# A four-layer graph network on eight cores: one fixed order of 621 steps replaced by another

## The chip, the cores and the metric

The kernel runs on the 8 cores of one Trainium2 chip. The time is that of the slowest core, in device microseconds. The cores don't exchange data: each handles 4 of the 32 graphs.

## The reference, cut to what matters

A graph has 256 nodes with 256 features each. Four layers follow on each other, all driven by the same matrix `adj` (0 or 1, int32):

```python
# L0: transformer layer
nx = ln(x); q, k, v = nx @ wq + bq, nx @ wk + bk, nx @ wv + bv         # 8 heads of 32
attn = softmax(q k^T / sqrt(32) + where(adj > 0, 0.1 * adj, -inf))
x1 = x + (attn v) @ wo + bo
x = x1 + gelu(ln(x1) @ w1 + b1) @ w2 + b2                              # 256 -> 1024 -> 256
# L1: attention with a mask, 8 heads, then LayerNorm of (h + x)
# L2: attention with one head of 256, then LayerNorm of (x + out @ Wo + bo)
# L3: per label d = 1..4 the mean over neighbours, then a gate unit
agg = einsum(mask_d / (count_d + eps), hid); out = relu(agg @ Wd^T + bd)
r = sigmoid(out @ Wri + hid @ Wrh); z = sigmoid(out @ Wzi + hid @ Wzh)
n = tanh(out @ Wni + r * (hid @ Wnh)); out = ln((1 - z) * n + z * hid)
```

## The kernel before

**Tiles.** A core works on two graphs at once, called slots 0 and 1, and does so twice (turn 0 and turn 1). A 256x256 matrix lies as two row blocks of 128 partitions, so most tiles are 128x512. The two slots run shifted against each other: while one is in attention the other is in its MLP or in a later layer.

**Precision.** Matmuls take their operands split into a high and a low part (`tTh`/`tTl`, `WH`/`WL`, `kh`/`kl`), and three products (L1255 high by high, L1257 with the low weights, L1262 with the low activations) make one. The high part comes from ScalarE or GpSimd, the low part mostly from VectorE as a difference, so a matmul group waits first for ScalarE and last for VectorE.

**The order.** The work is cut into named steps, such as `("qk", 1, 0)` for the projections q and k of slot 1 in layer 0. One list, `STEPS`, holds all of them in a fixed order. Each engine's program walks that list and executes the steps that it has a part in; `Tally` counts what lies behind and so gives each semaphore wait its number. The list therefore sets the order within each engine (the DMA queue on SP and GpSimd's included), and semaphores alone hold the engines together. An engine does nothing out of order: what stands behind a waiting instruction waits too.

```python
            walk(e, t, {"load_adj": load_adj, "load_x": load_x, "store": store, "load_cols": load_cols, "load_ln": load_ln,
                        "load_first": load_first, "load_second": load_second, "load_ring": load_ring, "split": split,
                        "fold2": fold2})
```

**Steps that the text below names.**
- `stats`, `centre`, `norm`, `turn`, `turn_low` are a LayerNorm and the transposes behind it. `stats` is L1009 (sums, VectorE), L1013 (aggregate), L1016 (a 128x2 `tensor_scalar` that adds epsilon) and then L615 on GpSimd (power -0.5); `centre` is L1033, `norm` L1043, the transposes are L1360 on TensorE, their copies L779 on ScalarE and L1050 on VectorE. The kinds `in`, `mid`, `l1`, `l2`, `fin` say which LayerNorm.
- `qk`, `qk_low`, `v`: projections; ScalarE writes `qh`, `kh` (L796) and `V` (L779), VectorE the low parts (L1059).
- `pair` (L1395, scores of two heads on TensorE), `score` (L1071 on VectorE adds the mask `nb` and takes the maximum; L809 on ScalarE is the exponential), `turn_p` (transposes of the probabilities, L1408, copied by L779), `pv` (L1425), `recip` (L1078, L1081), `heads` (L1090), `heads_low` (L1096), `proj`.
- `keeps` (L991 a reduction of `nb`, L994 a 128x2 `tensor_scalar`): whether a row has a neighbour, for the one-headed layer.
- `split` (GpSimd, L606 and L609, some with L603 ahead): a weight matrix is made into its high and low part. On SP the same step refills a two-buffer ring of raw weights when GpSimd is done with it.
- `spread` (L1552 on TensorE, copy L779 on ScalarE): counts of the last layer. Its copy goes into the ring's buffer, and so waits for every split.
- `residual` (L667, GpSimd), `prep_edge`, `prep_zero`, `prep_mask`, `prep_bias` (mask `nb` from `adj`), `gains` (L919 to L929, small constants), `gates`, `cand`, `turn_back`, `store` (the end of the last layer).

## Time and profile before

| | us |
|---|---|
| median of 3 runs | 375.32 (372.09 to 385.95) |
| the profiled execution | 373.84 |
| its span, slowest core (core 0) | 372.1 |
| fastest core of that execution (core 7) | 367.6 |
| TensorE busy, core 0 | 330.2 (89% of the span) |
| VectorE / ScalarE / GpSimd busy | 245.6 / 206.4 / 153.6 |

The 1.74 us between the span and the execution's own time lie outside the span. Busy TensorE time is time in which a matmul is under way, at whatever clock the throttle grants; a stretch at half clock shows as busy. The difference of 41.9 us between the span and TensorE's busy time is where another order could save something, apart from the clock.

### The profile page before, as it was taken

What the parts mean: (1) busy time and instruction counts of PE and PEld (TensorE: products, weight loads), DVE (VectorE), ACT (ScalarE), POOL (GpSimd) and SP (SyncE); (2) the same over time, 40 slices, a digit from 0 to 9 for tenths busy, and PEclk for the clock granted to TensorE, in tenths of its full rate; (3) what the DMA queues carried; (4) which work ended last, traced back from release to release, by engine and by line L of the source; (5) the groups of instructions that cost most, each with busy time, mean ns of one, the idle gap of its engine ahead of it and who ended that gap; (6) DMA issues with size and microseconds to landing.
All of it is one profiled execution on the core that took longest, in us unless ns stands there. A gap on an engine that the chain in (4) does not pass through costs nothing. (4 is left out here: it accounts for less than half of the span.)

```text
span 372.1 us, 7497 instructions; the slowest of 8 cores (367.6 to 372.1 us)
## 1 busy us (share of the span) xinstructions
PE 330.2 (89%) x2766; PEld 293.8 (79%) x2766; DVE 245.6 (66%) x705; ACT 206.4 (55%) x532; POOL 153.6 (41%) x184
## 2 busy tenths in 40 slices
PE   2898899999988989997999989998999898999980
PEld 2777778879866879986779968886987577999980
DVE  3876845483586578578768486656366769867545
ACT  2478778578666640366630477967768753213130
POOL 4266968304787114653114653300250201315742
PEclk9969999999996899999989999998999999999997
DMA  7921220231222010001000000000000000000001
GB/s 169 329 98 29 58 66 21 58 92 52 59 85 86 1 30 0 2 2 29 3 26 4 30 0 3 29 3 2 0 2 1 2 2 0 2 1 3 2 0 56
DMA packets 7764, 13.34 MB, mean 36 GB/s; under 512 B 816, under 2 KB 3888, under 8 KB 7600
## 3 DMA queue, kind: packets, MB, share of 16 engines
q1 hardware_dynamic: 7728, 12.87, 11.6%
q8 instruction: 22, 0.36, 0.4%
q14 instruction: 14, 0.11, 0.1%
HBM read 11.81 MB, written 1.05 MB: 35 GB/s over the span
## 5 line engine op out<-in xcount | busy, mean ns | idle before, releaser
L809 ACT ACTIVATE S<-S,nmax 128x256 f32<-128x256 f32 x128 | 63.6, 499 | 12.8 <-DVE nmax L1071 12.7
L615 POOL TENSOR_TENSOR rstd<-rstd,power 128x2 f32<-128x2 f32 x20 | 16.0, 798 | 104.3 <-DVE rstd L1016 104.1
L1071 DVE CUSTOM_DVE_ANT_0 S<-bank,nb 128x256 f32<-128x256 f32 x128 | 47.4, 418 | 13.8 <-PE bank L1395 13.6
L779 ACT ACTIVATE PT<-bank 128x512 f32<-128x512 f32 x66 | 39.1, 592 | 26.8 <-PE bank L1408 18.1
L1408 PE MATMUL bank<-ident,S 128*128 128x128 f32 x256 | 43.3, 294 | 9.8 <-ACT PT L779 9.5
L1255 PE MATMUL bank<-tTh,WH 128*128 128x256 f32 x176 | 46.4, 295 | 2.5 <-ACT tTh L779 2.4
L1113 DVE TENSOR_TENSOR hl<-hf,hh 128x512 fp32r<-128x512 f32 x31 | 25.0, 810 | 32.2 <-POOL hh L672 32.2
L1257 PE MATMUL bank<-tTh,WL 128*128 128x256 f32 x176 | 45.0, 287 | 0.0
L1408 PEld LDWEIGHTS bank<-ident,S 128*128 128x128 f32 x256 | 30.2, 148 | 17.1 <-ACT PT L779 14.1
L672 POOL TENSOR_SCALAR hh<-hf 128x512 fp32r<-128x512 f32 x31 | 20.7, 668 | 55.0 <-PE bank L1262 20.7
L1255 PEld LDWEIGHTS bank<-tTh,WH 128*128 128x128 f32 x176 | 34.1, 194 | 4.4 <-ACT tTh L779 3.8
L1257 PEld LDWEIGHTS bank<-tTh,WL 128*128 128x128 f32 x176 | 34.2, 194 | 0.0
L1262 PE MATMUL bank<-tTl,WH 128*128 128x256 f32 x176 | 28.9, 288 | 0.0
L1395 PE MATMUL bank<-kh,qh 32*128 32x256 f32 x128 | 21.9, 339 | 3.6 <-DVE kl L1059 2.3
L1262 PEld LDWEIGHTS bank<-tTl,WH 128*128 128x128 f32 x176 | 24.8, 195 | 0.0
L809 ACT ACTIVATION_READ_ACCUMULATOR S<-S,nmax 128x1 f32 x128 | 24.2, 189 | 0.0
L609 POOL TENSOR_TENSOR WL<-rc,WH 128x512 fp32r<-128x512 f32 x18 | 23.5, 1306 | 1.5
L779 ACT ACTIVATE tTh<-bank 128x512 fp32r<-128x512 f32 x21 | 12.5, 597 | 17.9 <-PE bank L1360 17.8
L1360 PE MATMUL bank<-ident,nx 128*128 128x128 f32 x64 | 13.1, 316 | 10.3 <-DVE nx L1043 10.3
L1395 PEld LDWEIGHTS bank<-kh,qh 32*128 32x128 f32 x128 | 12.5, 191 | 12.1 <-issue 6.1
L1255 PE MATMUL bank<-WH,tTh 128*128 128x256 f32 x72 | 20.4, 313 | 1.1 <-ACT tTh L779 1.1
L1255 PE MATMUL bank<-hh,WH 128*128 128x256 f32 x84 | 21.3, 287 | 0.0
(240 smaller groups left out, 920.2 us busy)
## 6 DMA issues: line engine op xcount, KB each, us to landing
rc<-weights SPq DMA_DIRECT2D x22, 256.0 KB, 2.7
rowv<-rows SPq DMA_DIRECT2D x1, 1536.0 KB, 13.0
xin<-x SPq DMA_DIRECT2D x4, 256.0 KB, 2.9
adjb<-adj SPq DMA_DIRECT2D x4, 256.0 KB, 3.8
out<-res_y SPq DMA_DIRECT2D x4, 256.0 KB, 2.1
S<-weights SPq DMA_DIRECT2D x3, 256.0 KB, 6.3
hf<-weights SPq DMA_DIRECT2D x1, 512.0 KB, 12.4
res_y<-weights SPq DMA_DIRECT2D x1, 512.0 KB, 13.1
```

The costliest lines, as they stand in the source:

```text
L609: e.tensor_tensor(lo, part, f32(hi), ALU.subtract).then_inc(split_lo, 1)
L615: e.tensor_tensor(rstd[:, s, :], rstd[:, s, :], power[:, :], ALU.pow).then_inc(rstd_ok, 1)
L672: e.tensor_scalar(half_hi(t)[:, slot, :], half_f(t)[:, slot, :], 1.0, 0.0, ALU.mult, ALU.add).then_inc(done, 1)
L779: e.activation(dst, src, ACT.Copy).then_inc(done, 1)
L809: e.activation(S[:, h % SLOTS, r, :], S[:, h % SLOTS, r, :], ACT.Exp, bias=nmax[:, h % SLOTS, r:r + 1], scale=-1.0, accum_out=rsum[:, r, h ...
L1071: e.tensor_tensor_reduce(S[:, h % SLOTS, r, :], halved(h % 2)[:, r, :], nbias[s][a][:, r, :], 1.0, 3.3e38, ALU.add, ALU.min, nmax[:, h % S ...
L1113: tt(half_lo(t)[:, slot, :], half_f(t)[:, slot, :], f32(half_hi(t)[:, slot, :]), ALU.subtract).then_inc(done, 1)
L1255: e.matmul(dst, lh, rh, start=first and n == 0, stop=False, skip_group_check=True)
L1257: e.matmul(dst, *other, start=False, stop=False, skip_group_check=True)
L1262: ins = e.matmul(dst, *low, start=False, stop=last and n == len(terms) - 1, skip_group_check=True)
L1395: ins = e.matmul(halved(one % 2)[:, r, :], left[p:p + HD, s, c, r * P:r * P + P], right[p:p + HD, s, c, :], start=n == 0, stop=n == 2)
L1408: ins = e.transpose(halved(2)[:, k, r * P:r * P + P], S[:, h % SLOTS, r, k * P:k * P + P], ident[:, :])
```

## The change

The 621 steps are the same, and every function behind them is the same; only the list `STEPS` is written in another order. The order comes from a planner in which GpSimd is taken to hold up VectorE operations while it works on SBUF; before, small VectorE operations were excepted from that, and now they are not. No number of the planner is in the program. Of the list, one line before and after:

```diff
-    ("keeps", 1), ("recip_turn", 0, 1), ("pv", 0, 1, 7), ("heads", 0, 1), ("pair", 1, 1, 0), ("keeps", 0),
...
+    ("turn_p", 0, 1, 2), ("keeps", 0), ("up", 1, 0), ("up", 1, 1), ("turn_p", 0, 1, 3), ("up", 1, 2), ("down", 1, 0),
...
+    ("pair", 0, 1, 3), ("split", "wd", 3), ("down", 1, 3), ("keeps", 1), ("mlp_sum", 1), ("turn_p", 0, 1, 5),
```

**First place: VectorE at the start of the kernel**, up to the first scores. Before (`xin` is the graph, `halves`, `bias` and `PT<-ones,colv` belong to `gains`):

```order
L929 TENSOR_SCALAR PT<-ones,colv 128x128 x2
L1050 TENSOR_TENSOR tTl<-bank,tTh 128x512
L980 TENSOR_SCALAR nb<-adjb 128x512
L935 SCALAR_TENSOR_TENSOR WL<-S,WH 128x512
L1009 BN_STATS st<-xin 128x6 x2
L1013 BN_AGGR mv<-st 128x2 x2
L1016 TENSOR_SCALAR rstd<-mv 128x2
L1059 SCALAR_TENSOR_TENSOR ql<-bank,bias,qh 128x256 x2
L1059 SCALAR_TENSOR_TENSOR kl<-bank,colv,kh 128x256 x2
L942 TENSOR_TENSOR WL<-PT,WH 128x512
L947 TENSOR_TENSOR rowv<-bank,rowv 128x256
L1071 ISA S,nmax<-bank,nb 128x256
```

The same place in the changed kernel:

```order
L1050 TENSOR_TENSOR tTl<-bank,tTh 128x512
L1009 BN_STATS st<-xin 128x6 x2
L1013 BN_AGGR mv<-st 128x2 x2
L1016 TENSOR_SCALAR rstd<-mv 128x2
...
L929 TENSOR_SCALAR PT<-ones,colv 128x128 x2
L1059 SCALAR_TENSOR_TENSOR ql<-bank,bias,qh 128x256 x2
L1059 SCALAR_TENSOR_TENSOR kl<-bank,colv,kh 128x256 x2
L942 TENSOR_TENSOR WL<-PT,WH 128x512
L947 TENSOR_TENSOR rowv<-bank,rowv 128x256
L985 TENSOR_SCALAR nb<-adjb 128x512
L1071 ISA S,nmax<-bank,nb 128x256
```

The statistics of slot 1's graph and the mask (L980, now ahead of this piece) no longer stand between the transposes and the low parts of q and k; the constants of `gains` do instead, and one `prep_zero` (L985) stands ahead of the first score. On SP the loads of this stretch now stand in the order x0, ln, adj0, q0, k0, cols, v0, x1, o0, rows, w1, adj1, ring.

**Second place: VectorE in layer 1 of slot 0**, first turn. Before:

```order
L1059 SCALAR_TENSOR_TENSOR kl<-bank,colv,kh 128x256 x2
L1078 RECIPROCAL rec<-rsum 128x16
L1081 COPY nx<-rec 128x512
L991 TENSOR_REDUCE keep<-nb 128x2
L994 TENSOR_SCALAR keep<-keep 128x2
L1090 TENSOR_TENSOR nx<-bank,nx 128x512
L991 TENSOR_REDUCE keep<-nb 128x2
L994 TENSOR_SCALAR keep<-keep 128x2
L1096 TENSOR_TENSOR tTl<-nx,tTh 128x512
L1071 ISA S,nmax<-bank,nb 128x256
```

After:

```order
L1059 SCALAR_TENSOR_TENSOR kl<-bank,colv,kh 128x256 x2
L1078 RECIPROCAL rec<-rsum 128x16
L1081 COPY nx<-rec 128x512
L1090 TENSOR_TENSOR nx<-bank,nx 128x512
L1096 TENSOR_TENSOR tTl<-nx,tTh 128x512
L1071 ISA S,nmax<-bank,nb 128x256
```

Both `keeps` have moved ahead, into the MLP of slot 1. Around the same place the last weight splits move behind: of the six of the gate unit, `ri`, `zi`, `nh` and `ni` now stand later on GpSimd, behind the residuals of that stage, and with them their refills on SP; the load of the next graph's `adj` stands later on SP.

**Third place: ScalarE at the start of the second turn of slot 1** (`V<-bank` is the value projection's eviction, which follows `v`'s matmuls on TensorE). Before:

```order
L887 ACTIVATE hf<-bank,bias 128x256 x4
L779 ACTIVATE tTh<-nx 128x512
L796 ACTIVATE qh<-bank,bias 128x256 x2
L796 ACTIVATE kh<-bank,colv 128x256 x2
L779 ACTIVATE V<-bank 128x512
L895 ACTIVATE res_y<-hf,colv 128x256 x2
L809 ACTIVATE S,rsum<-S,nmax 128x256 x4
```

After:

```order
L887 ACTIVATE hf<-bank,bias 128x256 x4
L796 ACTIVATE qh<-bank,bias 128x256 x2
L796 ACTIVATE kh<-bank,colv 128x256 x2
L779 ACTIVATE tTh<-nx 128x512
L895 ACTIVATE res_y<-hf,colv 128x256 x2
L809 ACTIVATE S,rsum<-S,nmax 128x256 x4
L779 ACTIVATE PT<-bank 128x512 x2
L809 ACTIVATE S,rsum<-S,nmax 128x256 x2
L779 ACTIVATE V<-bank 128x512
```

`v` of slot 1 stood between the projections q, k and the first `pair`; now it stands behind `turn_back` of slot 1, after two `pair` steps.

In the stage where the first turn of slot 0 ends (the LayerNorm `fin`), `stats` of `fin` now stands ahead of `score(0,0,3)` on VectorE, and `centre` and `norm` of `fin` ahead of `a2` of slot 1. From the last MLP on, the order is the same but for a few neighbours.

## Rows read from the trace of the kernel before

**Rows 1.** The head of the page: span, and busy time of each engine (part 1).
```profile
span 372.1 us, 7497 instructions; the slowest of 8 cores (367.6 to 372.1 us)
PE 330.2 (89%) x2766; PEld 293.8 (79%) x2766; DVE 245.6 (66%) x705; ACT 206.4 (55%) x532; POOL 153.6 (41%) x184
```

**Rows 2.** Instructions of one line: ns min/median/max, first to last start in us.
```profile
L1013 DVE BATCH_NORM_AGGREGATE mv<-st x40: 160/174/184, 4.5 to 367.3; 128x2 f32<-128x6 f32 x40
...
L1016 DVE TENSOR_SCALAR rstd<-mv x20: 169/169/515, 5.0 to 367.5; 128x2 f32<-128x2 f32 x20
...
L994 DVE TENSOR_SCALAR keep<-keep x4: 171/296/564, 106.3 to 273.7; 128x2 f32<-128x2 f32 x4
```

**Rows 3.** Timeline of VectorE and GpSimd, 44 to 47 us: start, duration in us.
```profile
44.02 0.62 POOL L606 TENSOR_SCALAR WH<-rc 128x512 fp32r<-128x512 f32 x1
44.72 1.27 POOL L609 TENSOR_TENSOR WL<-rc,WH 128x512 fp32r<-128x512 f32 x1
45.06 0.41 DVE L1013 BATCH_NORM_AGGREGATE mv<-st 128x2 f32<-128x6 f32 x2
45.50 0.52 DVE L1016 TENSOR_SCALAR rstd<-mv 128x2 f32<-128x2 f32 x1
46.10 0.87 POOL L615 TENSOR_TENSOR rstd<-rstd,power 128x2 f32<-128x2 f32 x1
```

**Rows 4.** Timeline, 14 to 20 us; in brackets the idle before and its releaser.
```profile
14.74 0.75 DVE L1009 BATCH_NORM_STATS2 st<-xin 128x6 f32<-128x256 f32 x2
15.37 0.84 ACT L796 ACTIVATE kh<-bank,colv 128x256 fp32r<-128x256 f32 x2 [0.51 <-PE bank L1262]
16.72 0.86 DVE L1059 SCALAR_TENSOR_TENSOR kl<-bank,colv,kh 128x256 fp32r<-128x256 f32 x2
17.64 0.38 PE L1395 MATMUL bank<-kh,qh 32*128 32x256 f32 x2 [1.44 <-DVE kl L1059]
```

**Rows 5.** Timeline, 108 to 112 us.
```profile
108.85 0.56 DVE L994 TENSOR_SCALAR keep<-keep 128x2 f32<-128x2 f32 x1
...
111.42 0.39 PE L1395 MATMUL bank<-kh,qh 32*128 32x256 f32 x2 [0.64 <-DVE nmax L1071]
```

**Rows 6.** Timeline, 171 to 176 us.
```profile
171.96 0.76 DVE L1009 BATCH_NORM_STATS2 st<-bank 128x6 f32<-128x256 f32 x2
...
174.28 0.87 DVE L1033 SCALAR_TENSOR_TENSOR res_y<-bank,mv,rowv 128x256 f32<-128x256 f32 x2
...
175.30 0.36 PE L1255 MATMUL bank<-tTh,kh 128*128 128x256 f32 x1 [0.88 <-DVE res_y L1033]
```

**Rows 7.** Timeline, 214 to 217 us.
```profile
214.84 0.84 ACT L796 ACTIVATE kh<-bank,colv 128x256 fp32r<-128x256 f32 x2
...
215.72 0.88 DVE L1059 SCALAR_TENSOR_TENSOR kl<-bank,colv,kh 128x256 fp32r<-128x256 f32 x2
...
216.65 0.38 PE L1395 MATMUL bank<-kh,qh 32*128 32x256 f32 x2 [0.43 <-DVE kl L1059]
```

**Rows 8.** Stretches: length, busy PE PEld DVE ACT POOL (instructions), granted clock, DMA share, GB/s.
```profile
114.10:124.40 10.30, 9.49 (x49) 8.30 (x47) 4.98 (x18) 6.53 (x21) 6.52 (x8) 0.50 0.17 52
215.00:226.00 11.00, 8.97 (x81) 7.18 (x80) 9.67 (x38) 8.40 (x25) 4.61 (x5) 1.00 0.00 0
316.00:361.00 45.00, 45.00 (x374) 44.64 (x374) 30.12 (x59) 11.86 (x28) 20.17 (x23) 1.00 0.01 1
...
18.50:21.90 3.40, 3.40 (x18) 3.35 (x16) 2.69 (x12) 1.48 (x5) 0.42 (x1) 0.51 0.75 266
```

**Rows 9.** GpSimd and ScalarE around the last splits, and the ring's refill (page, part 6).
```profile
118.41 1.27 POOL L609 TENSOR_TENSOR WL<-rc,WH 128x512 fp32r<-128x512 f32 x1
119.64 1.43 POOL L667 TENSOR_TENSOR res_y<-res_y,rowv 128x256 f32<-128x256 f32 x2
...
133.48 0.60 ACT L779 ACTIVATE rc<-bank 128x512 f32<-128x512 f32 x1
...
rc<-weights SPq DMA_DIRECT2D x22, 256.0 KB, 2.7
```

More of the change, by code:

```diff
@@ new lines @@
+    ("turn_back", 1), ("residual", 0, "mid"), ("score", 1, 0, 3), ("v", 1, 0), ("turn_p", 1, 0, 3), ("score", 1, 0, 2),
+    ("norm", 0, "mid"), ("turn", 0, "norm"), ("stats", 1, "fin"), ("centre", 1, "fin"), ("pair", 1, 0, 2),
+    ("turn_p", 1, 0, 2), ("prep_zero", 0), ("turn_low", 0, "norm"), ("up", 0, 0), ("up", 0, 1), ("up_low", 0, 0),
+    ("up", 0, 2), ("up", 0, 3), ("score", 1, 0, 5), ("pv", 1, 0, 3), ("score", 1, 0, 4), ("down", 0, 0),
+    ("pair", 1, 0, 3), ("up_low", 0, 1), ("turn_p", 1, 0, 5), ("down", 0, 1), ("score", 1, 0, 6), ("up_low", 0, 2),
@@ new lines @@
+    ("score", 1, 0, 7), ("down", 0, 2), ("up_low", 0, 3), ("turn_p", 1, 0, 6), ("recip", 1, 0), ("down", 0, 3),
+    ("turn_p", 1, 0, 4), ("mlp_sum", 0), ("norm", 1, "fin"), ("turn_p", 1, 0, 7), ("turn", 0, "sum"),
+    ("residual", 1, "in"), ("turn_low", 0, "sum"), ("recip_turn", 1, 0), ("pv", 1, 0, 7), ("qk", 0, 1), ("v", 0, 1),
+    ("heads", 1, 0), ("qk_low", 0, 1), ("store", 1), ("pair", 0, 1, 0), ("heads_low", 1, 0), ("score", 0, 1, 1),
+    ("score", 0, 1, 0), ("proj", 1, "o0"), ("stats", 1, "mid"), ("centre", 1, "mid"), ("turn_p", 0, 1, 0),
```

203 lines of the change are left out of this document (96 added, 107 removed).

## The prediction

> **What bounds the kernel now.** I read the page's head first. TensorE is busy for 330.2 of 372.1 us, VectorE for 245.6, GpSimd for 153.6 [rows 1]. TensorE is the bound, and what an order can give back is its 41.9 us without a matmul. The work is the same after the change, so the time can move in three ways only: a wait of TensorE becomes shorter or longer, a VectorE or GpSimd instruction is held up more or less, or the clock of TensorE changes.
>
> Next I looked at what the change is about, small VectorE operations that are lengthened while GpSimd works. There are 40 aggregates (L1013), and their longest is 184 ns against a median of 174; 20 operations of L1016, median 169 and longest 515; and four of L994, 171 to 564 [rows 2]. The timeline shows the two kinds side by side: two aggregates take 0.41 us for both in the middle of GpSimd's subtraction of 1.27 us, and the `tensor_scalar` behind them takes 0.52 and ends about when GpSimd does, at 46.0 [rows 3]. So one kind of small operation is held and another isn't. For L1016 the median equals the shortest, so at least 10 of the 20 were not held, and by their timeline two were, the longer by 515 - 169 = 0.35 us. Of L994 two were, the longer by 564 - 171 = 0.39. Four holds of at most that are under 1.5 us in the whole kernel, and that only if each lay on TensorE's path. Avoiding holds cannot be what moves the time much; the moves made for its sake have to be priced as moves.
>
> Last I looked where TensorE waits next to a moved step. The largest waits at such places are 1.44 us ahead of the first scores [rows 4], 0.64 at 111.42 [rows 5], 0.88 at 175.30 [rows 6] and 0.43 at 216.65 [rows 7]. From 316 to 361 us TensorE is busy for 45.00 of 45.00 us [rows 8], and the order there is nearly the same, so I count no change at the end.
>
> **The Trainium skill on held operations.** Of the 40 aggregates, whose one input and output lie in on-chip memory, none is held; of the 24 `tensor_scalar`, four are [rows 2, 3]. The Trainium skill, "SBUF — State Buffer", section "Who interferes with whom", says that a VectorE instruction with at most one SBUF input outside the two-port modes doesn't contend with GpSimd, while `tensor_scalar` can enter such a mode and then one of the two waits fully. The trace agrees, and the rule speaks against a planner that takes every small operation as held: by it, an order that keeps the aggregates clear of GpSimd gains nothing from that, and by the planner's assumption it would gain a hold for each. The sum below needs neither.
>
> **The change part by part.** The sum is made against the profiled execution's 373.84 us, of which 1.74 lie outside the span; that execution is 0.4% below the median of the runs shown.
>
> *Start.* Before, slot 1's statistics (two operations from 14.74, 0.75 us, then the aggregates and L1016) stand ahead of `ql` and `kl`; `kh` ends at 15.37 + 0.84 = 16.21, `kl` starts at 16.72 and ends at 17.58, and the first `pair` starts at 17.64 [rows 4]. After, the statistics stand earlier. The constants of `gains` that take their place are small and wait for the columns alone. Then `kl` can start at 16.21 at best and end at 17.07, which is 0.5 us sooner. One `prep_zero` is added ahead of the first score, and I take 0.1 back for it: -0.4. The bounds are -0.5 and 0: zero because GpSimd, which has all eight early splits ahead of its next power, is busy up to 45.99 before that power at 46.10 [rows 3], and slot 1's LayerNorm behind it can absorb what is won.
>
> *`keeps` in layer 1.* Before, two reductions and two L994 stand ahead of `heads_low` and of the score whose maximum `pair(1,1,1)` waits for; the second L994 alone takes 0.56 us at 108.85, and TensorE then waits 0.64 us for VectorE [rows 5]. After, they lie in slot 1's MLP. The wait can shrink by at most its 0.64; but ScalarE and the LayerNorm l1 behind it are close. I take -0.3, bounds -0.6 and 0. In the MLP they cost nothing as long as VectorE has time there: they are 1.2 us or so of an engine that is busy for 66% [rows 1].
>
> *Late splits.* `ri`, `zi`, `nh` and `ni` move behind two residual steps of 1.43 us. Before, the last split ends at 118.41 + 1.27 = 119.68, and the copy of `spread` that waits for all splits starts at 133.48 [rows 9]. After, two residuals (2.9), two plain splits (0.62 + 1.27 each, rows 3), one with a scaling ahead (2.5), one refill from the ring (2.7) and the last split (1.9) follow on each other, 13.8 us. Starting about 117 us (119.64 less the split that then no longer stands right ahead, an estimate), this ends at about 131. The cover is then some 2.5 us instead of 13.8; past that, each microsecond counts in full. I take 0, bounds 0 and +3.
>
> *End of slot 0's first turn.* `stats` of `fin` (0.76 us, with the aggregates and L1016 about 1.3 us) now comes ahead of `score(0,0,3)`, and `centre` (0.87) ahead of `a2`'s first operand [rows 6]. Before, `score(0,0,2)` waited behind that `centre` at 174.28, so one of the two scores already bears such a delay. TensorE has `a2` and transposes between, and its 0.88 us idle at 175.30 waits for the same VectorE. I take +0.4, bounds 0 and +1.3 (the whole of `stats` uncovered).
>
> *`v` of slot 1.* Before, `v` fills TensorE between the projections and the first `pair`; even so TensorE waits 0.43 us for `kl`, which ends at 215.72 + 0.88 = 216.60 [rows 7]. That chain (`kh` 0.84, `kl` 0.88) stays. After, nothing like `v` fills it, and the hole ahead of `pair` grows by `v`'s matmuls, about 1.6 us (the hole between `kh`'s start at 214.84 and the `pair` at 216.65 less the 0.43 idle is 1.4, which bounds it from below), to about 2 us. The same 1.6 us of matmuls then stand after `turn_back`, where TensorE had idled in pieces: from 215 to 226 it is busy for 8.97 of 11.00 us, so 2.03 us are free, 0.43 of them this one [rows 8]. If all of it falls into the other 1.60 us, the move costs nothing; if none, +1.6; if the score chain behind starts sooner, since VectorE no longer waits on `V`'s eviction on ScalarE, -0.4. I take 0.
>
> *The rest.* Where neighbours change places in the MLP stages, a wait of 0.3 to 0.7 us goes at some and comes at others; I take 0 with bounds of 0.6 on both sides.
>
> Sum: -0.4 - 0.3 + 0 + 0.4 + 0 + 0 = -0.3, so 373.84 - 0.3 = 373.5 us. All bounds on one side give -0.5 - 0.6 - 0.4 - 0.6 = -2.1 (371.7) and 3 + 1.3 + 1.6 + 0.6 = +6.5 (380.3); without the late splits, whose cover I computed, +3.5 (377.3).
>
> **The rivals.**
>
> *Faster, by the clock.* From 114.10 to 124.40 the granted clock is 0.50, 1.2 of 2.4 GHz, with TensorE busy for 9.49 us [rows 8]. It fell 2.7 us after the wait of 0.64 at 111.42 [rows 5], and another fall, 18.50 to 21.90, came 0.9 us after the wait of 1.44 [rows 4, 8]. If the denser order at either place avoids the fall, half of the busy time comes back: 9.49 / 2 = 4.7 us, which gives 373.5 - 4.7 = 368.8. For it: both waits are among those that the change shortens, and the cores of one execution, with the same work, spread from 367.6 to 372.1 [rows 1]. Against: neither wait goes away, and the late splits, the residuals and slot 1's MLP stay around that place. Chance 0.15.
>
> *Slower, by the hole ahead of `pair(1,0,0)`.* With the same idle time in pieces the clock is 1.00 from 215 to 226 [rows 8]. A single hole of 2 us is larger than the 1.44 after which it fell at the start. A fall of 3.4 us there costs 1.7 (375.2), one as long as that at 114.10 costs 4.7 to 5.1, and with `v` then uncovered, +1.6, up to 373.5 + 6.7 = 380.2. It decides against my sign as soon as there is a fall at all, and against "no change" only above a fall of some 15 us. For it: the idle pieces come together. Against: ahead of the hole stand `gates` and two projections without a gap. Chance 0.17.
>
> *Slower, by the late splits.* If a ring refill waits on SP behind the moved load of `adj`, `spread` waits up to 3 us: 376.5. The load stands behind the last refill but for none that is still needed, so I give 0.05.
>
> *The change doesn't do what it says.* The holds, 1.5 us at most, lie off the path, and every wait is where it was: 373.8. It cannot be told from my forecast by the time and is counted with it.
>
> **How the numbers follow.** My forecast has 0.57 and its own range is 371.7 to 377.3; the rivals have 0.15, 0.17 and 0.05, and 0.06 are left for a wait that I have not seen, half on each side. The range reaches down to the faster rival, 368.8, less a little, since a median of other runs can stand 0.4% from this execution, and up to the slower one's middle: 368.2 to 379.2. Two per cent, about what a measurement of this kernel can tell from no change, is 7.5 us, 366.4 and 381.3. Below is reached if both falls are avoided on every core and waits shrink too: 0.06. Above, only with the second rival at its upper end or more, or the unseen wait: 0.08. Within: 0.86.
>
> **What would show it.** In the profile after, TensorE's wait ahead of the first scores should be about 1.0 instead of 1.44; no L994 should stand between 104 and 112 us; the last L609 of the first turn should end near 131 and the first copy of `spread` not wait for it; TensorE should show a wait of about 2 us for `kl` near 216 and fewer pieces up to 224; and the stretch near 114 should still show the half clock. I am wrong if TensorE's busy time at full clock stays and its waits move by more than 3 us in sum, or if a fall of the clock stands near 217.

## The result and the profile after

The changed kernel is slower: 377.01 us in the median of 10 runs, before 372.39 us in the median of 10 on the same chips; the ratio is 1.0134 with a 95% interval of 1.0095 to 1.0173, so 3.5 to 6.4 us are lost. Its profiled execution took 376.92 us, with 375.1 in the span. The forecast was 373.5. The ratio and all that follows leave out runs that a slower state of the chip disturbed.

The head of the page of the changed kernel, as [rows 1] of before:

```profile
span 375.1 us, 7497 instructions; the slowest of 8 cores (369.5 to 375.1 us)
PE 331.9 (88%) x2766; PEld 294.1 (78%) x2766; DVE 246.8 (66%) x705; ACT 205.9 (55%) x532; POOL 151.6 (40%) x184
```

The fastest core is 1.9 us and the slowest 3.0 us longer. TensorE has the same 2766 matmuls and is busy for 1.7 us more, on spans that differ by 3.0, so it idles longer too. To see where, I compared the same step's end on each core. Half-clock time (granted clock 0.50) inside a stretch blurs this, so I took for each stretch only the cores that show none in it; their times agree within about 0.1 us in the last six stretches of the table. The table gives the time from the end of one step's matmuls to the end of another's, the median of such cores, in us; the first three stretches vary from core to core and from run to run, and the spread of the medians over the kernels that share the order there is given with them.

| from, to | before | after | difference | forecast |
|---|---|---|---|---|
| turn(0,in), pair(0,0,0): the start | 10.39 (10.2 to 10.6) | 10.82 (10.4 to 11.8) | +0.4 | -0.4 |
| proj(0,o0), fold2(0): LayerNorm mid, first MLP | 30.30 (30.3 to 30.5) | 31.05 (30.4 to 31.5) | +0.75 | 0 |
| v(1,1), pair(1,1,1): the place of keeps | 7.58 (7.3 to 7.6) | 7.11 (7.0 to 7.2) | -0.47 | -0.3 |
| proj(1,o1), gates_hid(1,zn): end of slot 0's first turn | 40.25 | 41.83 | +1.58 | +0.4 |
| gates_hid(1,zn), up(0,1): v of slot 1 | 22.37 | 22.46 | +0.1 | 0 |
| up(0,1), turn(1,norm): second turn, MLP of slot 0 | 26.99 | 27.37 | +0.38 | |
| turn(1,norm), qk(1,1): MLP of slot 1 | 21.06 | 21.40 | +0.34 | 0 for the three |
| qk(1,1), proj(0,o1) | 8.84 | 9.16 | +0.32 | |
| proj(0,o1), gates_out(0) | 56.97 | 56.91 | -0.06 | 0 |

The matmuls of each stretch are the same before and after, but for one `turn_p` that moved from the row of up(0,1) into the next, so of these two rows only the sum, +0.72, compares.

The sum is +3.3 us. The mean core's last transposes end 3.62 us later in all. Half-clock time ahead of them, halved, is 8.39 us on the mean core before and 8.57 after, so in this pair of executions the clock explains 0.2 of it. Over all runs it explains more: the mean core takes 372.8 us in 9 runs after and 368.1 to 368.3 before (17, 18 and 8 runs in three rounds of the experiments), 4.5 us less, at mean granted clocks of 0.969 and 0.972. By these shares of the span, 11.5 us against 10.1 to 10.5 are lost to the clock, so an estimate of 1.1 to 1.4 of the 4.5 us is the clock's, and the rest, some 3.3 us, is the waits of the table.

**The largest row** has two parts, and they part at the end of proj(1,vo2). From the end of proj(1,o1) to there it takes 20.85 us before and 22.03 after, +1.18; from there to gates_hid(1,zn) 19.40 and 19.80, +0.40. The first part is there as early as the end of pair(0,0,2): 7.74 us behind proj(1,o1) before, 8.94 after. Before, that `pair` doesn't wait; after, `stats` and `centre` of fin stand ahead of the scores whose maxima it needs:

```profile
172.86 0.38 PE L1395 MATMUL bank<-kh,qh 32*128 32x256 f32 x2
```

```profile
171.61 0.76 DVE L1009 BATCH_NORM_STATS2 st<-bank 128x6 f32<-128x256 f32 x2
...
174.09 0.87 DVE L1033 SCALAR_TENSOR_TENSOR res_y<-bank,mv,rowv 128x256 f32<-128x256 f32 x2
...
175.70 0.38 PE L1395 MATMUL bank<-kh,qh 32*128 32x256 f32 x2 [0.73 <-DVE nmax L1071]
```

The second part shows from 190 to 205 us. First before, then after (columns as in [rows 8]):

```profile
190.00:205.00 15.00, 15.00 (x135) 14.14 (x134) 11.31 (x23) 3.64 (x8) 5.72 (x8) 1.00 0.07 19
```

```profile
190.00:205.00 15.00, 13.77 (x117) 12.11 (x116) 12.00 (x28) 3.27 (x6) 4.46 (x7) 1.00 0.08 19
```

The two windows overstate it: core 0 of before is at half clock from 185.8 to 189.2 us, and a wait of 0.69 us stands just ahead of the window. Counted over the 15 us behind the end of proj(1,vo2), TensorE idles 0.75 us on the cores of before without half clock, and 1.21 to 1.23 on all eight after.

The chain that leads there is on VectorE. In the timeline of before, `count_low` (L1176 to L1184) stands ahead of the copy `turn_low` (L1050), and the eviction of proj(1,vo2), L1109, starts at once when TensorE is done; the LayerNorm l2 (L1009) follows:

```profile
184.10 0.17 DVE L1176 TENSOR_SCALAR rcnt<-bank 128x8 f32<-128x8 f32 x1 [0.60 <-PE bank L1543]
185.25 0.69 DVE L1050 TENSOR_TENSOR tTl<-bank,tTh 128x512 fp32r<-128x512 f32 x1
187.89 0.69 DVE L1109 TENSOR_TENSOR res_y<-bank,res_y 128x512 f32<-128x512 f32 x1 [1.33 <-PE bank L1262]
188.62 0.75 DVE L1009 BATCH_NORM_STATS2 st<-res_y 128x6 f32<-128x256 f32 x2
```

After, VectorE idles 1.75 us for ScalarE's copy, and `recip` and `count_low` come between it and the eviction, which starts 0.64 us after proj(1,vo2)'s end at 189.77 (0.62 to 0.64 on all eight cores, against 0.09 on the cores of before without half clock); behind it TensorE waits twice, once for ScalarE's copy of probabilities and once for what GpSimd makes of the LayerNorm's result:

```profile
188.07 0.69 DVE L1050 TENSOR_TENSOR tTl<-bank,tTh 128x512 fp32r<-128x512 f32 x1 [1.75 <-ACT tTh L779]
188.68 0.24 DVE L1078 RECIPROCAL rec<-rsum 128x16 f32<-128x16 f32 x1
...
189.30 0.16 DVE L1176 TENSOR_SCALAR rcnt<-bank 128x8 f32<-128x8 f32 x1
...
190.41 0.68 DVE L1109 TENSOR_TENSOR res_y<-bank,res_y 128x512 f32<-128x512 f32 x1
...
192.93 1.07 PE L1425 MATMUL bank<-PT,V 128*32 128x256 f32 x16 [0.42 <-ACT PT L779]
...
195.23 0.71 PE L1571 MATMUL bank<-qh,kh 128*128 128x256 f32 x4 [0.47 <-POOL kh L687]
```

**The start**, as [rows 4]. VectorE's `first_low` of v0 (1.15 us on this core, 0.68 on the other seven) stands ahead of the transposes' low part; the constants of `gains` end at 16.43. ScalarE's `qh` waits for one of them (L927), and `second` on TensorE (L1315) reads the last (L929):

```profile
12.48 1.15 DVE L935 SCALAR_TENSOR_TENSOR WL<-S,WH 128x512 fp32r<-128x512 f32 x1 [0.82 <-ACT WH L747]
13.56 0.68 DVE L1050 TENSOR_TENSOR tTl<-bank,tTh 128x512 fp32r<-128x512 f32 x1
...
15.95 0.48 DVE L929 TENSOR_SCALAR PT<-ones,colv 128x128 f32<-128x128 f32 x2
16.08 0.84 ACT L796 ACTIVATE qh<-bank,bias 128x256 fp32r<-128x256 f32 x2 [3.63 <-DVE ones_r L927]
...
16.58 1.10 PE L1315 MATMUL bank<-PT 128*128 128x256 f32 x4
17.75 0.87 DVE L1059 SCALAR_TENSOR_TENSOR kl<-bank,colv,kh 128x256 fp32r<-128x256 f32 x2
18.67 0.38 PE L1395 MATMUL bank<-kh,qh 32*128 32x256 f32 x2 [0.99 <-DVE kl L1059]
```

The wait of 1.44 us that was to shrink was one core's: ahead of the first `pair` before, core 0 waits 1.44 us, core 1 1.19 and the other six 0.98; after, all eight wait 0.98 or 0.99. What grew is the time from the end of `qk` to the end of `pair`: 2.81 or 2.82 us on those six cores before, 3.18 to 3.21 on seven of eight after, since `second` now starts 0.11 to 0.13 us behind the end of `qk` where before it started 0.16 ahead of it. These 0.36 us stand in most cores of every kernel with the changed order at the start; the rest of the row is within what varies from run to run.

**Held operations**, as [rows 2] and [rows 3]:

```profile
L1013 DVE BATCH_NORM_AGGREGATE mv<-st x40: 158/174/184, 4.5 to 370.4; 128x2 f32<-128x6 f32 x40
...
L1016 DVE TENSOR_SCALAR rstd<-mv x20: 168/170/1262, 5.0 to 370.6; 128x2 f32<-128x2 f32 x20
...
L994 DVE TENSOR_SCALAR keep<-keep x4: 169/630/802, 87.5 to 280.6; 128x2 f32<-128x2 f32 x4
```

```profile
44.98 1.28 POOL L609 TENSOR_TENSOR WL<-rc,WH 128x512 fp32r<-128x512 f32 x1
45.03 1.26 DVE L1016 TENSOR_SCALAR rstd<-mv 128x2 f32<-128x2 f32 x1
46.37 0.87 POOL L615 TENSOR_TENSOR rstd<-rstd,power 128x2 f32<-128x2 f32 x1
```

The order that was made with small operations taken as held has the small ones held longer: on these slowest cores L1016 takes up to 1.26 us instead of 0.52, and the longest L994 0.80 instead of 0.56. What all L994 take beyond 0.17 us is 0.6 us in sum on the mean core before and 1.7 after. At 45.03 the hold ends with GpSimd's subtraction, which starts 0.26 us later than before, and the power behind it too. The aggregates are free of it as before. By the Trainium skill, "SBUF — State Buffer", section "Who interferes with whom", the operation that comes second waits for the whole of the other one; these rows agree.

This L1016 belongs to LayerNorm mid, and here the hold lies on TensorE's path; it is what the second row of the table is made of. On the cores without half clock, over all kernels, that stretch takes 30.3 to 30.8 us where L1016 isn't held and the power follows at once. It takes 31.4 to 31.6 on the six cores where L1016 takes 1.19 to 1.26 us, and 31.5 to 31.6 on the four where L1016 itself is free but the power behind it waits for GpSimd's subtraction.

**At the place of keeps**, as [rows 5], the wait that I meant to shrink is still there, 0.62 against 0.64 us, although the stretch is 0.47 us shorter (what did shrink stands at e12):

```profile
113.33 0.38 PE L1395 MATMUL bank<-kh,qh 32*128 32x256 f32 x2 [0.62 <-DVE nmax L1071]
```

**The hole ahead of pair(1,0,0)**, as [rows 7], first on the slowest core, then the stretch behind the same hole on core 1:

```profile
218.98 0.38 PE L1395 MATMUL bank<-kh,qh 32*128 32x256 f32 x2 [1.84 <-DVE kl L1059]
```

```profile
218.00:221.40 3.40, 3.40 (x18) 3.33 (x16) 1.78 (x9) 2.08 (x8) 2.03 (x2) 0.50 0.00 0
```

It is 1.84 us long, and five of eight cores show 3.4 us at half clock right behind it, where before had none. From gates_hid(1,zn) to up(0,1) these five take 23.16 to 23.96 us and the other three 22.46 or 22.47, so a fall of 3.4 us costs 0.7 to 1.5 us.

**The late splits.** The last one of the first turn ends at 129.5 to 132.5 us, where 131 was forecast. On the seven cores with half-clock time near 114 us the copy of `spread` starts 2.0 us or more behind it. Core 0 has none there, and its copy waits for the split, which ends at 130.64:

```profile
130.67 1.34 ACT L779 ACTIVATE rc<-bank 128x512 f32<-128x512 f32 x2 [0.22 <-POOL WL L609]
```

### The profile page after: what moved, and what is told of

Its sections match the earlier page's. It is cut to its first block, busy times and chain, and to the rows that moved or that the text cites. A ratio compares the mean times of both kernels' runs of the same rounds, so it can differ in the third digit from the quotient of the medians.

```text
span 375.1 us, 7497 instructions; the slowest of 8 cores (369.5 to 375.1 us)
## 1 busy us (share of the span) xinstructions
PE 331.9 (88%) x2766; PEld 294.1 (78%) x2766; DVE 246.8 (66%) x705; ACT 205.9 (55%) x532; POOL 151.6 (40%) x184
## 3 DMA queue, kind: packets, MB, share of 16 engines
q1 hardware_dynamic: 7728, 12.87, 11.8%
## 4 chain that ended last, share of the span: by engine, by line
PE 60%; DVE 15%; ACT 11%; issue 6%; DMA 3%; POOL 2%; SPq 1%; POOLq 0%; DVEq 0%; ACTq 0%
PE bank L1255 13%; PE bank L1257 12%; PE bank L1262 11%; ACT S L809 4%; PE bank L1571 4%; PE bank L1408 4%; PE bank L1425 4%; PE bank L1395 3%; PE bank L1360 3%; DVE S L1071 3%; DMA S<-weights 2%; ACT PT L779 2%; PE bank L1516 2%; DVE res_y L1109 2%; DVE nx L1043 2%
## 5 line engine op out<-in xcount | busy, mean ns | idle before, releaser
L809 ACT ACTIVATE S<-S,nmax 128x256 f32<-128x256 f32 x128 | 63.8, 501 | 12.1 <-DVE nmax L1071 11.8
L615 POOL TENSOR_TENSOR rstd<-rstd,power 128x2 f32<-128x2 f32 x20 | 16.9, 843 | 91.4 <-DVE rstd L1016 91.2
L1255 PE MATMUL bank<-tTh,WH 128*128 128x256 f32 x176 | 48.3, 305 | 0.6 <-ACT tTh L779 0.5
L1257 PE MATMUL bank<-tTh,WL 128*128 128x256 f32 x176 | 46.4, 294 | 0.0
L1255 PEld LDWEIGHTS bank<-tTh,WH 128*128 128x128 f32 x176 | 35.6, 202 | 2.7 <-ACT tTh L779 1.8
L1257 PEld LDWEIGHTS bank<-tTh,WL 128*128 128x128 f32 x176 | 35.6, 202 | 0.0
L609 POOL TENSOR_TENSOR WL<-rc,WH 128x512 fp32r<-128x512 f32 x18 | 23.4, 1300 | 1.5
L1050 DVE TENSOR_TENSOR tTl<-bank,tTh 128x512 fp32r<-128x512 f32 x21 | 14.5, 689 | 13.4 <-ACT tTh L779 13.4
```

What stands on the lines that cost most here:

```text
L609: e.tensor_tensor(lo, part, f32(hi), ALU.subtract).then_inc(split_lo, 1)
L809: e.activation(S[:, h % SLOTS, r, :], S[:, h % SLOTS, r, :], ACT.Exp, bias=nmax[:, h % SLOTS, r:r + 1], scale=-1.0, accum_out=rsum[:, r, h ...
L1255: e.matmul(dst, lh, rh, start=first and n == 0, stop=False, skip_group_check=True)
L1257: e.matmul(dst, *other, start=False, stop=False, skip_group_check=True)
```

## The experiments

All kernels hold the same 621 steps; only the order of some differs, and nothing is left out. Theory W says that the loss is made of waits at separate places, and each comes back by itself; theory C that it is the clock; theory H that it is held VectorE work. Six of the runs (e8, e9, e13, e14, e16, e17) were made once, and of e10, e7 and e15 one or two runs count, so there the stretches of the profiled execution are compared and not the totals.

### Stretches put back

The first four runs each exchange one stretch of the list between the two orders (`after[i:j]` are steps i to j of the changed list, `by=before` sorts them as they stand in the other).

```diff
-STEPS = after
+STEPS = before[:138] + after[138:]                                    # e1
+STEPS = before[:138] + sorted(before[138:285], by=after) + before[285:] # e2
+STEPS = after[:294] + sorted(after[294:377], by=before) + after[377:]   # e3
+STEPS = after[:377] + sorted(after[377:488], by=before) + after[488:]   # e4
```

> The changed order with its first 138 steps (0 to about 73 us) put back into the order of before. Theory W (waits at separate places): in the two traces the end of fold2(0) is 0.9 us later after the change once half of every half-clock time is taken off; this comes back and nothing else does, so the run is 0.9 us (up to 1.5 with the half-clock time near 46 us) below the changed kernel, ratio to before about 1.010. Rival C (the clock): what is lost is extra half-clock time, of which the changed kernel has most at 45 to 54 us on three cores; then the slowest core gains about 3 us and the ratio is 1.004 to 1.006. Rival H (holds): VectorE work lengthened beside GpSimd is 1.9 us more in sum after the change, spread over the kernel; less than 0.5 comes back.

Measured: ratio 1.006 (1.0024 to 1.0097). The start took 10.41 us and proj(0,o0) to fold2(0) 30.41: the values of before. The other stretches kept those of after, the end of the first turn 41.82; only gates_hid(1,zn) to up(0,1) can't be compared, as all eight cores fell behind the hole there. The four cores at half clock near 46 us are gone too, and the mean core gains 1.9 us, more than the 1.1 us of the two stretches; here W and C both hold a part. H holds one too: 0.64 us come back at LayerNorm mid, where no L1016 takes more than 0.41 us now.

> The order of before, with steps 138 to 285 alone (73 to 160 us: keeps ahead into the MLP, late splits behind) in the order of the change. Theory W: this stretch gains about 0.5 us in the trace after the change (from +0.9 late at 73 us to +0.4 at 160); so 0.3 to 0.6 us faster than before, ratio 0.998 to 1.000. Rival C: if the half-clock time near 110 us goes away with the denser order, 3 to 5 us faster, 0.987 to 0.992. A stall of spread on the late splits would show as +1 to +3 us instead.

Measured: ratio 0.9984 (0.9944 to 1.0023). v(1,1) to pair(1,1,1) took 7.06 us against 7.58. The half-clock time near 113 us is 6.8 us on all eight cores, where before has some 10 on five of them. `spread` doesn't wait on any core. So this part of the change is the one that gains, about 0.5 us in waits; it can't be told from no change in the total.

> The changed order with steps 294 to 377 (165 to 214 us: the end of slot 0's first turn, with its LayerNorm fin) back in the order of before. Theory W: the largest term sits here, 2.0 us between the end of turn(1,l1) and the gates; it comes back, so the run is about 2 us below the changed kernel, ratio to before 1.006 to 1.009. Rival C: no fall of the clock lies between 165 and 214 us in the changed kernel, so nothing comes back, ratio 1.013. Rival H: at most 0.5 us.

Measured: ratio 1.0106 (1.0053 to 1.016). The stretch from proj(1,o1) to gates_hid(1,zn) took 40.24 us, that of before to 0.01; all of the 1.58 us came back. The other stretches are as after, and the mean core of its four runs is 1.6 us below that of the changed kernel. W holds; C and H don't for this stretch.

> The changed order with steps 377 to 488 (214 to 276 us: v of slot 1 and the second turn's MLPs) back in the order of before. Theory W: 0.7 us comes back from waits, and the half-clock times near 216 us that five of eight cores show go with the single hole ahead of pair(1,0,0), worth another 0.8 us on the mean core; ratio to before 1.008 to 1.011. Rival C: the falls near 216 are the main cause; then 2 us or more comes back on the slowest core, ratio below 1.008.

Measured: ratio 1.0171 (1.0117 to 1.0224), slower than the changed kernel. My cut lay in the wrong place: `heads` of slot 0 stayed behind the projections and `heads_low` came ahead of `qk_low`, so VectorE waited for ScalarE there, and a new hole opened ahead of the same `pair`. On core 3:

```profile
217.33 0.56 PE L1395 MATMUL bank<-kh,qh 32*128 32x256 f32 x2 [2.33 <-DVE kl L1059]
```

```profile
217.40:234.50 17.10, 16.41 (x87) 14.55 (x88) 9.62 (x35) 8.68 (x24) 3.10 (x4) 0.50 0.00 0
```

Behind a hole of 2.33 us, five cores were at half clock for 13.7 to 17.1 us and a sixth for 6.8. From gates_hid(1,zn) to up(0,1) the two cores that didn't fall took 24.28 us and the six 26.97 to 29.72. The three stretches of the second turn took 26.99, 21.06 and 8.84 us, exactly those of before. So what the MLPs lose comes back (W), and the failed part shows what the clock can cost behind a hole.

### The second turn and the hole

```diff
-STEPS = after
+STEPS = after[:352] + sorted(after[352:488], by=before) + after[488:]   # e5
```

> The changed order with steps 352 to 488 back in the order of before: as in the run that put back 377 to 488, but with heads and heads_low of slot 0 back ahead of the projections q and k of slot 1, so that no VectorE work that waits for ScalarE stands ahead of their low parts. Theory W: the waits between 216 and 276 us give back 0.7 to 1.1 us on the mean core, and the hole ahead of pair(1,0,0) shrinks to below 0.6 us. Theory C' (a hole of 1.8 us or more there is followed by half-clock time, a smaller one isn't): no core or one shows a fall between 214 and 226 us, against five in the changed kernel and six in the earlier run. Then the run is 1.5 to 2 us below the changed kernel, ratio to before 1.007 to 1.010. Rival: the falls come from the stage of fin ahead of it; then they stay on five cores or more.

Measured: ratio 1.011 (1.0095 to 1.0125). The three stretches took 26.99, 21.06 and 8.84 us again: 1.04 us back. The hole is 0.42 us, and no core falls between 214 and 226; TensorE's waits there are those of before, in pieces:

```profile
217.11 0.38 PE L1395 MATMUL bank<-kh,qh 32*128 32x256 f32 x2 [0.42 <-DVE kl L1059]
...
221.89 0.66 PE L1408 MATMUL bank<-ident,S 128*128 128x128 f32 x4 [0.69 <-ACT PT L779]
...
223.91 0.66 PE L1408 MATMUL bank<-ident,S 128*128 128x128 f32 x4 [0.93 <-ACT PT L779]
```

The total fell by less than I expected; on the mean core it is 1.3 us below the changed kernel. The rival falls too: the stage of fin ahead of the hole still has nearly the changed order (41.64 us, 0.19 back), and no core fell.

```diff
 # before, second turn of slot 1 (e7)
-("qk_low", 1, 0), ("v", 1, 0), ("pair", 1, 0, 0), ...
+("qk_low", 1, 0), ("pair", 1, 0, 0), ..., ("score", 1, 0, 2), ("v", 1, 0),
```

> The order of before with one step moved: v of slot 1 in the second turn from ahead of pair(1,0,0) to behind turn_back(1) and score(1,0,2). Theory C': TensorE's wait ahead of pair(1,0,0) becomes one hole of 1.8 to 2 us and half-clock time of 3.4 us or more follows between 215 and 226 us on four or more cores, where before had none; in waits the move costs between -0.4 and +0.4 us on the mean core; so the ratio is 1.001 to 1.006. Rival (the fall has to do with what else the change moved): no core falls there, and the ratio is 1.000.

Measured: 376.08 and 377.42 us, against a median of 372.22 before in the same round, so above the expected ratio; the mean core is only 0.4 us longer. The hole became 1.84 us; three of eight cores fell behind it, for 6.8 to 10.2 us, one fewer than expected. gates_hid(1,zn) to up(0,1) took 22.37 us on the cores that didn't fall, as before: the move itself costs nothing, the clock behind its hole does. The slowest core of the profiled execution, 374.3 us, is one of the three.

```diff
 # after (e15)
-("qk_low", 1, 0), ("pair", 1, 0, 0), ..., ("score", 1, 0, 3), ("v", 1, 0),
+("qk_low", 1, 0), ("v", 1, 0), ("pair", 1, 0, 0), ..., ("score", 1, 0, 3),
```

> The changed order with v of slot 1 in the second turn put back ahead of pair(1,0,0), nothing else. Theory C': the hole ahead of pair(1,0,0) is filled but for 0.4 us, and at most one core shows half-clock time between 214 and 226 us, where the runs with the hole had 32 of 56 cores and those without it 1 of 24 or fewer; in waits it costs 0.0 to 0.4 us, so the run is 0 to 1.5 us below the changed kernel, ratio 1.009 to 1.013. Rival (chance): the falls stay on three cores or more.

Measured: 376.71 and 380.87 us. The hole ahead of `pair` is 0.42 us, and yet six cores fell, between 222 and 226 us. At that place `v`'s matmuls are missing now, and TensorE waits in one piece there; on core 6:

```profile
224.77 1.00 PE L1408 MATMUL bank<-ident,S 128*128 128x128 f32 x4 [1.44 <-ACT S L809]
```

```profile
225.30:232.10 6.80, 6.80 (x37) 5.98 (x38) 3.39 (x11) 4.16 (x9) 0.70 (x1) 0.50 0.00 0
```

So my expectation fell, and by its wording the rival holds. That the fall moved with the single hole is read from this run after the fact; on all eight cores the hole is 1.41 to 1.44 us, shorter than the 1.8 that the theory asked for. Over all profiled executions, a single wait of 1.84 us there (13 kernels) was followed by half clock on 56 of 104 cores; 2.33 us (e4) on 6 of 8, 1.44 (e15) on 6 of 8; with the same time in pieces of at most 0.93 us (4 kernels) on 3 of 32. Which cores fall isn't the same from one execution to the next. The stage ahead may have a part: with the order of before there (e3, e7) 4 of 16 cores fell behind the 1.84 us, with the changed order 52 of 88, and at 1 to 8 cores from execution to execution that isn't settled. The Trainium skill, "TensorE: Matmul & The Clock Gate", section "Part 1: The HAM clock gate", says that one and the same kernel runs a different number of matmuls at the slower clock at its start from one run to another; the 1 to 8 cores that fell behind one and the same hole vary likewise.

### Inside the stretch of fin

Here the rows are the stretch from proj(1,o1) to gates_hid(1,zn): 40.25 us before, 41.83 after.

```diff
 # after, first turn (e6: the first three moves, e9: the fourth, e10: the fifth, e11: all)
-("stats", 0, "fin"), ..., ("score", 0, 0, 3),     +("stats", 0, "fin"), ("a2", 1),
-("centre", 0, "fin"), ..., ("score", 0, 0, 2),    +("centre", 0, "fin"), ("score", 0, 0, 4),
-("norm", 0, "fin"), ("a2", 1),                    +("score", 0, 0, 6), ("norm", 0, "fin"),
-("turn_low", 1, "z2"), ..., ("count_low", 1),     +("count_low", 1), ("turn_low", 1, "z2"),
-("turn_p", 0, 0, 5), ("pv", 0, 0, 3),             +("turn_p", 0, 0, 4), ("turn_p", 0, 0, 5),
```

> The changed order with three steps alone moved back: stats of fin ahead of a2, centre of fin behind pair(0,0,2), norm of fin behind score(0,0,6). Theory W: these 3.0 us of VectorE work ahead of score(0,0,2) are what makes pair(0,0,2) and all behind it late; of the 1.7 us that the whole stretch gave back, 1.2 to 1.7 come back here; mean end of z2(1) about 1.3 us earlier against the stretch's start. Rival: the loss is in the other moved steps of the stretch (turn_p order, recip, pv behind spread); then less than 0.5 comes back.

Measured: 41.61 us; 0.22 of 1.58 came back, ratio 1.0106 (1.0058 to 1.0154). The rival holds by its number. But pair(0,0,2) ends 7.74 us behind proj(1,o1) again, so fin's three steps are what made it late by 1.20; by the end of z2(1) another delay has taken 0.96 of that (17.24 us, before 16.28).

> The changed order with one step moved: count_low of slot 1 back ahead of turn_low(1,z2) on VectorE (with recip it stands between that copy and the eviction of proj(1,vo2) in the changed order). Theory L: moving fin's three steps back gave only 0.2 us, and what the stretch loses is lost behind it, in the chain proj(1,vo2) -> LayerNorm l2 -> hidden -> agg(1,0), for which TensorE idles 0.4 and 0.5 us at 193 and 195 us; count_low holds the eviction up by 0.6 us, so the wait of pv or agg there shrinks by 0.4 to 0.6 us in sum. Theory E (all of the loss is early, in the scores of slot 0): nothing changes behind z2.

Measured: 41.29 us, 0.54 back, as theory L has it, and all of it behind proj(1,vo2).

> The changed order with turn_p(0,0,5) back behind turn_p(0,0,4), and turn_p(0,0,2) and turn_p(0,0,3) in each other's place, as before. Theory L: turn_p 5 is 0.6 us of matmuls put ahead of that chain; behind proj(1,vo2) it would fill time in which TensorE waits for the LayerNorm; so agg(1,0) ends 0.4 to 0.6 us sooner against the stretch's start, and the end of the stretch, gates_hid(1,zn), too. Theory E: the same or worse, since the eviction of turn_p 5 then has to wait for ScalarE (0.69 us idle at that place before the change).

Measured: 41.34 us, 0.49 back, the size that theory L has, but ahead of the end of proj(1,vo2) (21.55 us against 22.03) and not by filling time behind it.

> The changed order with all of these moves: count_low(1) back, turn_p 5 back (and 2 and 3 exchanged), and the three steps of fin back. Theory L: together they give back 1.3 to 1.7 of the 2.0 us that the stretch loses, as much as putting the whole stretch back did, and TensorE is busy for 14.6 us or more of 15 between 190 and 205 us (13.8 in the changed kernel). If under 0.9 us comes back, the rest lies in the order of gates_hid(1,r) and agg_low behind it. Ratio to before 1.007 to 1.010.

Measured: 41.11 us, 0.72 back, ratio 1.0068 (1.0029 to 1.0107). One by one the three gave 0.22, 0.54 and 0.49; together far from the sum of 1.25. Theory L, which asked for 1.3 or more, fell. TensorE is busy for less than expected:

```profile
190.00:205.00 15.00, 14.35 (x126) 13.31 (x127) 11.16 (x26) 3.19 (x7) 5.58 (x8) 1.00 0.07 19
```

So the rest was sought in halves:

```diff
-STEPS = after
+STEPS = after[:333] + sorted(after[333:377], by=before) + after[377:]   # e13
+STEPS = after[:294] + sorted(after[294:333], by=before) + after[333:]   # e14
+STEPS = after[:294] + sorted(after[294:312], by=before) + after[312:]   # e16
+STEPS = e16 with count_low, turn_p 5 and fin at their places of before  # e17
```

> The changed order with steps 333 to 377 alone (proj(1,vo2) to the projections of slot 1: LayerNorm l2, agg, gates_hid) back in the order of before; turn_p 5, count_low and fin's steps stay where the change has them. Theory L': the early half makes the LayerNorm l2 late, and the late half has no work left to fill the time; each half alone then gives back part, this one 0.6 to 1.0 of the 2.0 us. Rival E': the late half is neutral and all comes from the early half: under 0.3 here.

Measured: 41.95 us, 0.12 worse than the changed order. Alone the late half gives nothing: rival E', as far as this run goes. (Part of it, the steps from 352 on, gave 0.19 in e5.)

> The changed order with steps 294 to 333 alone (the scores of slot 0, fin's LayerNorm, z2, count_low) back in the order of before; turn_p 5 stays ahead of proj(1,vo2). Theory L': 0.8 to 1.3 of the 2.0 us comes back. Rival E': 1.6 or more. Rival late: under 0.5.

Measured: 41.01 us on the three cores without half clock, 0.82 back: the lower end of L', and half of what E' wants. Both halves together (e3) gave 1.59. So the late half is worth 0.77 us once the early one is in place, and nothing without it.

> The changed order with steps 294 to 312 alone back in the order of before: turn_adj, turn_p 0 and 1 and the scores 3 and 2 around the LayerNorm l1 of slot 1, with fin's statistics behind turn_low and its centre and norm behind pair(0,0,2). Theory P: what the early half loses besides turn_p 5 and count_low (about 0.6 of 1.7 us, by single moves) is the order of these steps, which opens 0.9 us ahead of turn(1,l1) and 0.7 ahead of pair(0,0,2); 0.8 to 1.2 us comes back by the end of the stretch. Rival Q: what stands between doesn't matter, the chain behind absorbs it; under 0.4 us comes back.

Measured: 41.76 us, 0.07 back: rival Q. As in e6, pair(0,0,2) is back at 7.74 us and the delay is there again at the end of z2(1), 17.39.

> The same, and count_low(1) and turn_p 5 (with 2 and 3 exchanged) back as well, fin's centre and norm at their places of before. Theory P: with that all of the stretch's loss of 1.7 us is named; 1.4 us or more comes back, and TensorE is busy for 14.8 us or more of 15 from 190 to 205. Rival Q: no more than the 0.6 us of the three moves without it.

Measured: 40.64 us, 1.19 back, against 0.72 without the dozen steps. TensorE is busy for the 14.8 us that P asked for, but P wanted 1.4 us back, and 0.4 are still out. Ahead of the end of proj(1,vo2) all is back (20.86 us, before 20.85); what is out stands behind it (19.78, before 19.40):

```profile
190.00:205.00 15.00, 14.81 (x130) 14.47 (x123) 12.28 (x21) 1.44 (x3) 7.33 (x9) 1.00 0.09 30
```

The dozen steps are worth nothing alone and 0.5 us with the other moves. Taking one delay away lets the next one bind, as e6 and e16 show at z2(1). So 1.18 us are lost ahead of proj(1,vo2), by the dozen steps, fin's three and `turn_p` together, and none of the three moved alone brings back more than 0.48 of it; the 0.4 behind it are the late half's order, which e17 leaves as changed and e3 puts back. That the whole loss comes from this order, and that it isn't the sum of single moves, is shown; a list of prices for the single steps doesn't exist.

### The start and keeps

```diff
 # after (e8)
-("prep_edge", 0), ("first_low", "v0"), ("turn_low", 0, "in"), ..., ("stats", 1, "in"), ("first", "v0"), ("gains",),
+("prep_edge", 0), ("turn_low", 0, "in"), ("gains",), ("first_low", "v0"), ..., ("stats", 1, "in"), ("first", "v0"),
```

> The changed order with two steps alone moved: turn_low of slot 0's first LayerNorm and gains go ahead of first_low of v0 and of slot 1's statistics on VectorE. Theory W: ScalarE's qh waits for the constants of gains, and the last product of q and k for turn_low; with both earlier, the first pair ends 0.4 to 0.7 us sooner than in the changed kernel (mean 18.93 us), and the gap to the order of before (18.27 to 18.45) closes. Rival: the loads, whose landing varies by up to 0.8 us from run to run, set this time; then it stays at 18.9 or more.

Measured: one run, 376.12 us. The end of `qk` came 0.54 us sooner than in the changed kernel, on the mean core, but the first `pair` ends at 18.74, only 0.19 sooner; the expectation was missed. On three cores the time from `qk` to `pair` is 2.81 or 2.82 us, that of before, so there the constants of `gains` are the cause. On the other five `pair` waits 1.38 to 2.05 us for `kl`, as core 0 of before did: the order has `first_low` of v0 and slot 1's statistics ahead of `ql` and `kl` again. The first transposes to the first `pair` took 10.38 us on the cores without half clock, where the kernels with the order of before have 10.2 to 10.6. Five cores showed half-clock time between 17 and 35 us, two of them 13.7 us long, where the changed kernel has it on four, for 3.4 to 10.2 us, and the mean end of the next projections is 0.7 us later. So the wait is explained in part.

```diff
 # before (e12)
-("keeps", 1), ("recip_turn", 0, 1), ..., ("pair", 1, 1, 0), ("keeps", 0),
+("turn_low", 1, "norm"), ("keeps", 0), ..., ("split", "nh", 0), ("keeps", 1), ("mlp_sum", 1),
```

> The order of before with two steps alone moved: both keeps of the first turn into the MLP of slot 1, where the change has them; the splits stay. If the 0.5 us that the stretch from 100 to 125 us gained is from keeps, it is here too, pair(1,1,1) ends 0.4 to 0.6 us earlier against qk(1,1), and the half-clock time near 113 us is 6.8 rather than 10.2 us on most cores; ratio 0.995 to 0.999. If it is from the late splits, there is no gain: 1.000.

Measured: ratio 0.9985 (0.9945 to 1.0025); v(1,1) to pair(1,1,1) took 7.54 us, as before, with 6.9 to 7.1 on four cores and 8.0 to 8.3 on four. Moving `keeps` alone gives nothing that can be told. The traces show what the long cores have and what is gone in the changed order: two VectorE operations on the path that are lengthened beside a split of GpSimd. On core 6:

```profile
106.78 1.26 POOL L609 TENSOR_TENSOR WL<-rc,WH 128x512 fp32r<-128x512 f32 x1
106.98 1.35 DVE L1081 COPY nx<-rec 128x512 f32<-128x512 f32 x1
```

This copy takes 0.77 to 1.35 us on 7 of 24 cores of the kernels with the splits of before there (before, e7, e12), each time beside an L609, and 0.43 on all 128 cores where the splits stand later; `heads_low` (L1096) takes 1.8 us on 6 of the 24 and at most 1.25 on the 128. So the gain is from the late splits; no run moved them alone.

No version was shown to be faster than the order of before; e2 and e12 can't be told from it.

## Why the prediction was wrong

The forecast was slightly faster, and the kernel is slower: the sign of the sum turned on the terms for the end of slot 0's first turn, the start and the rest, and on LayerNorm mid, which had no term.

- **The bound and the frame** held: the work is the same, TensorE bounds, and what moved are waits and the places of half clock.
- **Held small operations.** "Avoiding holds cannot be what moves the time much" held for what the planner avoids, but the holds grew instead, L1016 to 1.26 us and L994 to 0.80, and one of them lies on the path.
- **The start, -0.4, measured about +0.4,** of which 0.36 stand clear of what varies. Two steps failed. The 1.44 us were read off the one core that shows them; six of eight waited 0.98, so there was nothing to win. And "the constants of `gains` ... wait for the columns alone" left out who waits for them: `qh` and `second`, while they now stand behind 1.3 us of statistics.
- **LayerNorm mid, not priced, measured +0.1 to +1.2** (0.75 here): L1016 or the power behind it meets a split of GpSimd; e1 returned it.
- **`keeps`, -0.3, measured -0.47,** is a number that came out near by luck. e12 shows that the reason given was wrong: it is copies no longer lengthened beside splits. The wait of 0.64 that was to shrink is 0.62.
- **Late splits, 0:** the cover of 2.5 us was sized right on the cores with half clock near 114 us. On the 19 cores of all kernels with late splits that show none there, and on two with a short one, the copy of `spread` starts right behind the last split, 0.3 to 0.85 us later than on the others. What that costs TensorE isn't shown.
- **End of slot 0's first turn, +0.4 with bounds 0 and +1.3, measured +1.58.** This is the failure that matters most. The mechanism that I priced did happen, at nearly its upper bound: `stats` and `centre` of fin make pair(0,0,2) 1.20 us late. My reason for taking only 0.4 was a wrong reading: what stands behind the `centre` at 174.28 before are the scores 4 and 5; `score(0,0,2)` ends there by 171.44, ahead of fin's `stats`. And "the whole of `stats` uncovered" is not the upper bound of a reordered stretch: I left out the dozen steps around LayerNorm l1, `turn_p` 5 ahead of proj(1,vo2) and `count_low` behind `turn_low`, which keep 1.18 us lost when fin's steps are moved back (e6 gave 0.22), and the late half's 0.40.
- **`v`, 0,** held as a move (+0.1; 0.0 in e7). That TensorE would wait 2 us ahead of `pair` held too, 1.84.
- **The rest, 0 with bounds of 0.6, measured +1.04**, the same in every kernel with that order and gone in e4 and e5. The range was too narrow; which wait of these stretches grew wasn't taken apart.
- **The rivals.** The second one happened on five of eight cores: 3.4 us at half clock behind the hole. The price of 1.7 us that it named is too high; measured are 0.7 to 1.5. It isn't the main cause of the result: e5 has no fall there and is still slower than before by 1.1%. The first one happened in part: near 113 us three cores show about 10 us at half clock, where before five did.
- **The sum** was -0.3 and is +3.3 on the mean core of the profiled executions. Over all runs the mean core loses 4.5 us, by the estimate above 1.1 to 1.4 of them to the clock, and the slowest core 3.5 to 6.4. Why the changed order loses more to the clock is shown for the hole ahead of pair(1,0,0) alone.

## What to carry to other kernels

When a fixed order is changed all over, price every chain that ends at the bounding engine, with all small steps that now stand ahead of it on its second engine, and don't bound a stretch by its best-known move: delays on one path don't add, and filling work behind them decides what shows. Compare stretches that hold the same work, between the same two steps, on cores without half-clock time; in most of them 0.1 us can be told, where the time of the whole kernel tells 1.5. Look at a wait on all cores before pricing it: one core's may be its own. Where work is moved out of a gap, look at how long the single gap becomes, since the clock may answer to that even where the move itself is free.

## What was not expected of the hardware

- At one place of the kernel, idle time of TensorE in one piece of 1.4 to 2.3 us was followed by half clock on 68 of 120 cores, in pieces of at most 0.93 us on 3 of 32, and the longest of these times, 17.1 us, stood behind the longest hole, 2.33 us.
- A 128x2 `tensor_scalar` of 0.17 us took 1.26 us when it started 0.05 us behind a GpSimd subtraction of 1.28; the aggregate beside it was never held.
- A 128x512 copy of 0.43 us on VectorE took 0.77 to 1.35 us on the seven cores where it started during a GpSimd subtraction of some 1.3 us.
- Away from half-clock times, the last six stretches of the table, of 9 to 57 us, repeat within about 0.1 us on nearly all cores and from one execution to another.
